# Score matmuls of a windowed attention layer read 32 rows instead of 128 zero-padded ones

## Chip, cores and metric

The kernel runs on all 8 cores of one Trainium2 chip. The metric is the device time of one execution in microseconds, taken on the slowest core; lower is better. Every core computes the whole first layer's attention by itself, so the part that changes is the same work on each of them.

## What is computed

The reference is a two-layer transformer with post-normalization over 2048 tokens of width 128: attention with a window, a feed-forward layer of 8 experts, causal attention, and a feed-forward layer of 32 experts. The change lies in the first attention alone, cut here to what matters:

```python
q = (x @ Wq.T + bq).reshape(b, H, s, D)          # H = 16 heads, D = 8, s = 2048
k = (x @ Wk.T + bk).reshape(b, H, s, D)
v = (x @ Wv.T + bv).reshape(b, H, s, D)
mask = (j >= i - W_SIZE) & (j < i + W_SIZE)      # W_SIZE = 128
scores = jnp.where(mask, jnp.einsum('bhid,bhjd->bhij', q, k), 0.0) * D ** -0.5
out = jnp.einsum('bhij,bhjd->bhid', jax.nn.softmax(scores, axis=-1), v)
```

Outside the window a score is 0 and not minus infinity, so the keys there still count in the softmax, each with the weight exp(-max).

## The kernel before, in words

The 2048 tokens are 16 tiles of 128. The 16 heads are worked through as 4 groups `g` of 4 heads `a`. A head has 8 dimensions, but takes 32 rows: queries and keys are split into a rounded and a remaining part for accuracy, and the copies of both parts make 3 blocks of 8 rows, with a fourth that carries the maximum (below). So one group fills 128 partitions, head `a` in the quadrant of partitions 32a to 32a+31. The stacked queries lie in `q_st` (three buffers, one for each of three groups in flight) and the stacked keys in `k_st` (one buffer).

A score is a contraction over the 32 rows of one head. The kernel before does it with all 128 rows: `k_own` holds, for each head of the group, a copy of the keys in which the rows of the other three heads are zero. VectorE (L569) and GpSimd (L382) each zero one of its two buffers at the start, and for each group SyncE copies four quadrants of `k_st` into it by DMA (L371), once the four copies of the keys (L537) are done. Two matmuls read it, 256 of each:

- `rows` (L450), one per query tile and head, gives scores with the queries on the partitions. VectorE takes the maximum over the window out of it (L599).
- `scores` (L468), one per key tile and head, gives scores with the keys on the partitions. ScalarE takes the exponential (L559), GpSimd zeroes what lies outside the window (L390, L394), and TensorE multiplies by the values (`values`, L484, in four column tiles of 32).

Both cover three neighbouring tiles, 384 columns. Between the two, the maximum is brought into the stacked queries ("shift" L455, "lift" L615), so that the second matmul gives the difference to the maximum at once.

The order is one written list, made by `layer0_steps`, and each engine walks it and does its part. A round is one tile: four times one `scores` step, one `rows` step and up to two side steps. Side steps are the values of two tiles earlier, the sums over keys outside the window ("rest", L497 to L501), the transposed results ("output", L506), and the stack of the next group: transposed input (`x`, L416, copied by L519), projections (L422, and L425 that adds the bias with a contraction over 2 rows; L524, L525 and L586 take them apart), and transposes of keys and queries (L431, copied by L537) and of values (L435, copied by L529; L440). The scores of a group run 12 tiles behind its rows, so in most rounds a `scores` and a `rows` step of one or of two groups alternate. Group 0 is stacked ahead of everything, group 1 while group 0 has only rows.

The `rows` steps and most side steps share three PSUM banks and the `scores` steps have three others (before the first scores, all eight are shared). A matmul into a bank waits until the engine that read it before is done, and what stands behind it on TensorE waits too. The wait is attached to the weight load of the matmul, listed as PEld. A step's wait is written by `left(step)`, which names the semaphore of the engine that frees its bank.

Of the kernel before, what the change touches and what calls it, by code (L numbers as in the profile page):

```python
# [12 lines left out]
F32 = mybir.dt.float32  # L13
# [7 lines left out]
P = 128  # L21
# [17 lines left out]
G0 = 4  # L39
# [227 lines left out]
def layer0_attention(chip):  # L267
# [7 lines left out]
    with ExitStack() as ctx:  # L275
# [8 lines left out]
        k_x = sb("a0_k_x", [P, C0, G0, CP0, D0])  # L284
        v_x = sb("a0_v_x", [P, C0, G0, D0])
        q_st = sb("a0_q_st", [P, QB0, S], F32R)
        k_st = sb("a0_k_st", [P, S], F32R)
        k_own = sb("a0_k_own", [P, 2, G0, S], F32R)
        vT = sb("a0_vT", [G0 * D0, S])
        v_pv = sb("a0_v_pv", [P, 2, T, G0, Q0])  # L290
        v1 = v_pv[:, :, :, :, 0:D0 + 1]
# [13 lines left out]

        s_load, s_x, s_const, s_zero = sem("load"), [sem(f"x{g}") for g in range(NG0)], sem("const"), sem("zero")
        s_bank = sem("bank")
        s_copy, s_free = sem("copy"), sem("free")  # L310
        s_lift = sem("lift")
        s_bias, s_own, s_neg, s_e0, s_vsum = sem("bias"), sem("own"), sem("neg"), sem("e0"), sem("vsum")
        s_st, s_exp, s_mask, s_pv, s_oT = sem("st"), sem("exp"), sem("mask"), sem("pv"), sem("oT")
        s_tot, s_rec, s_y, s_res = sem("tot"), sem("rec"), sem("y"), sem("res")
        ln = NormSems(chip, "a0")
# [35 lines left out]
        row_of_y = lambda n: chip.y[0:2, n * 3:(n + 1) * 3, :].rearrange("p t e -> p (t e)")  # L351
        bias_in, bias_hi = row_of_y(0), row_of_y(1)
        quadrant = lambda a: slice(a * Q0, (a + 1) * Q0)

        with nc.Block() as block:
            @block.sync
            def _(sp):
                rows = io["x"].rearrange("(t p) e -> p t e", p=P)
                sp.dma_start(chip.x[:, 0:G0, :], rows[:, 0:G0, :]).then_inc(s_x[0], 16)
                sp.dma_start(chip.const[:, :], io["const"]).then_inc(s_load, 16)  # L360
                sp.dma_start(wqkv[:, :], io["wqkv0"]).then_inc(s_load, 16)
                sp.dma_start(bias_in, io["bqkv0"]).then_inc(s_load, 16)
                for g in range(1, NG0):
                    sp.dma_start(chip.x[:, g * G0:(g + 1) * G0, :], rows[:, g * G0:(g + 1) * G0, :]).then_inc(s_x[g], 16)
                sp.wait_ge(s_zero, 2)
                for g in range(NG0):
                    sp.wait_ge(*left(("k", g, TB - 1)))
                    if g >= 2:
                        sp.wait_ge(s_st, (g - 1) * NT0)
                    for a in range(G0):  # L370
                        sp.dma_start(k_own[quadrant(a), g % 2, a, :].bitcast(F32), k_st[quadrant(a), :].bitcast(F32)).then_inc(s_own, 16)  # L371

            @block.gpsimd
            def _(pool):
                nc.gpsimd.memset(neg_ones[:, :].bitcast(F32), -1.0).then_inc(s_const, 1)
                nc.gpsimd.memset(q_x[:, :, :, CP0 - 1, :], 0.0).then_inc(s_const, 1)
                nc.gpsimd.memset(k_x[:, :, :, CP0 - 1, :], 1.0).then_inc(s_const, 1)
                nc.gpsimd.memset(chip.eps[:, :], EPS).then_inc(s_const, 1)
                nc.gpsimd.memset(neg_rows[:, :, :, :], 0.0).then_inc(s_const, 1)
                nc.gpsimd.memset(v_pv[:, :, :, :, D0 + 1:Q0], 0.0).then_inc(s_const, 1)  # L380
                nc.gpsimd.memset(v_pv[:, :, :, :, D0:D0 + 1], 1.0).then_inc(s_const, 1)
                nc.gpsimd.memset(k_own[:, 1, :, :].rearrange("p a s -> p (a s)").bitcast(F32), 0.0).then_inc(s_zero, 1)  # L382

                for g in range(NG0):
                    for kb in range(T):
                        lo, hi_t = window(kb)
                        pool.wait_ge(s_exp, g * NT0 + (kb + 1) * G0)
                        pr = probs[:, (g * T + kb) % PB0, :, :]
                        if lo < kb:
                            nc.gpsimd.affine_select(out=pr[:, :, 0:P], in_=pr[:, :, 0:P], compare_op=ALU.is_gt,  # L390
                                                    fill=0.0, base=0, pattern=[[0, G0], [1, P]],
                                                    channel_multiplier=-1).then_inc(s_mask, 1)
                        if hi_t > kb:
                            nc.gpsimd.affine_select(out=pr[:, :, 2 * P:], in_=pr[:, :, 2 * P:], compare_op=ALU.is_ge,  # L394
                                                    fill=0.0, base=0, pattern=[[0, G0], [-1, P]],
                                                    channel_multiplier=1).then_inc(s_mask, 1)
                norm_gpsimd(chip, pool, ln)

            @block.tensor
            def _(pe):  # L400
                pe.wait_ge(s_load, 48)
                pe.wait_ge(s_const, 7)
                for step in steps:
# [39 lines left out]
                    elif what == "rows":  # L443
# [1 line left out]
                        t, a = n // G0, n % G0  # L445
                        lo, hi_t = window(t)
                        if n == 0:
                            pe.wait_ge(s_own, (g + 1) * G0 * 16)
                            pe.wait_ge(*left(("q", g, TB - 1)))
                        nc.tensor.matmul(bank[:, 0:(hi_t - lo + 1) * P], q_st[:, g % QB0, t * P:(t + 1) * P],  # L450
                                         k_own[:, b, a, lo * P:(hi_t + 1) * P], start=True, stop=True).then_inc(s_bank, 1)
                    elif what == "shift":

                        pe.wait_ge(s_neg, 2 * (2 * g + n) + 2)
# [1 line left out]
                                            ident_bf[:, :]).then_inc(s_bank, 1)  # L456
                    elif what == "scores":

                        kb, a = n // G0, n % G0
                        lo, hi_t = window(kb)  # L460
                        u = g * NT0 + n
                        if a == 0:
                            pe.wait_ge(s_lift, g * T + hi_t + 1)
                        if score_before(u) is not None:
                            pe.wait_ge(s_exp, score_before(u) + 1)
                        else:
                            pe.wait_ge(*left(holder(score_bank(u), early if u < late_score else late)))
                        nc.tensor.matmul(ps[:, score_bank(u), (lo - kb + 1) * P:(hi_t - kb + 2) * P], k_own[:, b, a, kb * P:(kb + 1) * P],  # L468
                                         q_st[:, g % QB0, lo * P:(hi_t + 1) * P], start=True, stop=True).then_inc(s_st, 1)
                    elif what == "values":  # L470

                        kb = n
# [38 lines left out]
            def _(act):  # L511
                act.wait_ge(s_load, 48)
                nc.scalar.activation(bias_hi.bitcast(F32R), bias_in, ACT.Copy).then_inc(s_bias, 1)
                for step in steps:
# [16 lines left out]
                    elif what in ("k", "q"):  # L531
                        at = number[step]
                        act.wait_ge(s_bank, at + 1)
                        if what == "k" and g:
                            act.wait_ge(s_own, g * G0 * 16)
                        st = k_st[:, :] if what == "k" else q_st[:, g % QB0, :]
                        nc.scalar.activation(in_order(st)[:, n * TB:(n + 1) * TB, :], plain_bank(at).rearrange("p (c r) -> p c r", r=P),  # L537
                                             ACT.Copy).then_inc(s_copy, 1)
                    elif what == "shift":
                        at = number[step]  # L540
                        act.wait_ge(s_bank, at + 1)
                        if g:
                            act.wait_ge(s_lift, (g - 1) * T + (n + 1) * HALF0)
                        nc.scalar.activation(lifts[:, n, :], plain_bank(at)[:, 0:P // 2].bitcast(BF16), ACT.Copy).then_inc(s_copy, 1)
                    elif what == "outside":
                        act.wait_ge(s_neg, 2 * (2 * g + n) + 1)
                        if g:
                            act.wait_ge(*left(("rest", g - 1, n)))
                        tiles = slice(n * HALF0, (n + 1) * HALF0)
                        nc.scalar.activation(e0[:, tiles, :], neg_max[:, g % 2, tiles, :], ACT.Exp, scale=SCALE0).then_inc(s_e0, 1)  # L550
                    elif what == "scores":
                        kb, a = n // G0, n % G0
                        lo, hi_t = window(kb)
                        u = g * NT0 + n
                        cols = slice((lo - kb + 1) * P, (hi_t - kb + 2) * P)
                        if g * T + kb >= PB0:
                            act.wait_ge(s_pv, g * T + kb + 1 - PB0)
                        act.wait_ge(s_st, u + 1)
                        nc.scalar.activation(probs[:, (g * T + kb) % PB0, a, cols], ps[:, score_bank(u), cols], ACT.Exp, scale=SCALE0).then_inc(s_exp, 1)  # L559
                    elif what == "gather":  # L560
                        act.wait_ge(s_pv, g * T + min(TB * n + TB + 1, T))
                        if g or n >= 2:
                            act.wait_ge(*left(("output", g - (n < 2), (n - 2) % TB)))
                        nc.scalar.activation(oT[:, n % 2, :], ps[:, OUT_BANK + n % 2, :], ACT.Copy).then_inc(s_oT, 1)
# [1 line left out]

            @block.vector
            def _(dve):
                nc.vector.memset(k_own[:, 0, :, :].rearrange("p a s -> p (a s)").bitcast(F32), 0.0).then_inc(s_zero, 1)  # L569
                dve.wait_ge(s_load, 48)  # L570
                dve.wait_ge(s_const, 7)
                nc.vector.tensor_copy(ident_bf[:, :], chip.ident).then_inc(s_const, 1)
# [1113 lines left out]
```

## Time and profile before

| what | value |
|---|---|
| median of 3 runs | 791.12 us (791.1 to 791.57) |
| span of the profiled execution, slowest core (core 2) | 788.4 us |
| outside that span (median less span) | 2.7 us |
| spans of the 8 cores | 781.1 to 788.4 us |
| granted clock of TensorE, mean of core 2 | 0.939 |
| busy: TensorE matmuls, VectorE, ScalarE, GpSimd | 708.2, 498.9, 451.3, 273.4 us |
| 256 matmuls L468 / 256 matmuls L450, busy | 93.6 / 89.8 us |
| 256 row maxima L599, busy; idle before them | 133.5; 33.8 us |

The span runs from the first to the last instruction of one profiled execution. Busy times of matmuls overlap one another and their ends are modelled, so TensorE's 90% does not mean that it could do no more. A granted clock of 1.00 is 2.4 GHz, 0.50 is 1.2 GHz. "Idle before" is the time that an engine stood still just ahead of an instruction, with the instruction or transfer that ended it.

### The profile page before, as it was taken

The numbers are of one execution on the slowest core, as the hardware profiler recorded it, in microseconds if no ns is written. First come the engines' busy times: TensorE is split into PE (matmuls) and PEld (weight loads), VectorE is DVE, ScalarE is ACT, GpSimd is POOL, SyncE is SP. The second block draws the span as 40 slices with busy tenths as digits, with TensorE's granted clock in tenths as the row PEclk, the third lists the DMA queues.
The fourth block names the chain that finished last, engine by engine and source line by source line (L and its number), as shares of the span: only waits on it lengthen the run. The fifth ranks groups of instructions, "written<-read, shape, count | busy, mean of one in ns | idle before, by whom it ended". The sixth has DMA issues, their size and how long they took to land. (4 is left out here: it accounts for less than half of the span.)

```text
span 788.4 us, 10725 instructions; the slowest of 8 cores (781.1 to 788.4 us)
## 1 busy us (share of the span) xinstructions
PE 708.2 (90%) x3560; PEld 476.4 (60%) x3560; DVE 498.9 (63%) x1220; ACT 451.3 (57%) x870; POOL 273.4 (35%) x288
## 2 busy tenths in 40 slices
PE   5696999999999884999999999977899999999796
PEld 1564555656666544787778778755455455445585
DVE  5078667857899636778888888675556554221323
ACT  2643478568566664899999999763122222222552
POOL 5000223322334442224444344220144464554252
PEclk9868899999999996899999999976799999999899
DMA  4211000200200002300001000027000000000000
GB/s 92 54 21 34 0 1 1 55 2 2 54 2 1 2 2 77 91 4 26 31 30 32 31 30 1 1 84 264 1 0 1 0 1 0 1 0 1 1 0 8
DMA packets 11562, 20.50 MB, mean 26 GB/s; under 512 B 882, under 2 KB 6388, under 8 KB 10996
## 3 DMA queue, kind: packets, MB, share of 16 engines
q1 hardware_dynamic: 11508, 19.82, 9.1%
q8 instruction: 29, 0.48, 0.3%
q14 instruction: 25, 0.20, 0.1%
HBM read 15.49 MB, written 0.13 MB: 20 GB/s over the span
## 5 line engine op out<-in xcount | busy, mean ns | idle before, releaser
L599 DVE CUSTOM_DVE_ANT_0 ps<-ps,const 128x384 f32<-128x384 f32 (+1 forms) x256 | 133.5, 563 | 33.8 <-PE ps L450 32.9
L1005 DVE TENSOR_TENSOR f_hid_lo<-f_hid,f_hid_hi 128x512 fp32r<-128x512 f32 x128 | 128.4, 1036 | 32.8 <-ACT f_hid_hi L975 32.8
L559 ACT ACTIVATE a_probs<-ps 128x384 f32<-128x384 f32 (+1 forms) x256 | 109.3, 482 | 68.4 <-PE ps L468 67.4
L1395 ACT ACTIVATE a_probs<-ps 128x512 f32<-128x512 f32 x72 | 41.3, 573 | 142.1 <-PE ps L1329 110.3
L1265 POOL TENSOR_TENSOR a_total<-a_total,a_probs 128x512 f32<-128x512 f32 (+1 forms) x64 | 77.3, 1207 | 80.0 <-ACT a_probs L1395 79.8
L468 PE MATMUL ps<-a_q_st,a_k_own 128*128 128x384 f32 (+1 forms) x256 | 93.6, 387 | 5.0 <-DVE a_row_max L599 5.0
L450 PE MATMUL ps<-a_k_own,a_q_st 128*128 128x384 f32 (+1 forms) x256 | 89.8, 373 | 9.2 <-DMA a_k_own<-a_k_st 4.3
L970 ACT ACTIVATE f_hid<-ps,f_w 128x512 f32<-128x512 f32 x128 | 86.4, 675 | 5.2 <-PE ps L801 3.9
L390 POOL TENSOR_SCALAR_AFFINE_SELECT a_probs<-a_probs 128x512 f32<-128x512 f32 x60 | 39.6, 660 | 135.0 <-ACT a_probs L559 135.0
L881 POOL TENSOR_TENSOR f_yT<-f_yT,f_gated 128x512 f32<-128x512 f32 x32 | 43.2, 1351 | 123.7 <-DVE f_gated L1017 123.7
L975 ACT ACTIVATE f_hid_hi<-f_hid 128x512 fp32r<-128x512 f32 x128 | 81.0, 633 | 6.0
L1427 DVE TENSOR_REDUCE a_row_max<-ps 128x1 f32<-128x512 f32 (+3 forms) x80 | 47.6, 607 | 49.4 <-PE ps L1305 31.3
L1342 PE MATMUL ps<-a_probs,x 128*128 128x512 f32 (+1 forms) x144 | 74.1, 599 | 0.0
L468 PEld LDWEIGHTS ps<-a_q_st,a_k_own 128*128 128x128 f32 x256 | 47.9, 192 | 38.2 <-ACT a_probs L559 26.0
L450 PEld LDWEIGHTS ps<-a_k_own,a_q_st 128*128 128x128 f32 x256 | 49.8, 199 | 22.9 <-ACT a_vT L529 6.9
L394 POOL TENSOR_SCALAR_AFFINE_SELECT a_probs<-a_probs 128x512 f32<-128x512 f32 x60 | 38.7, 646 | 71.7 <-ACT a_probs L559 71.7
L484 PE MATMUL ps<-a_probs,a_v_pv 128*32 128x256 f32 (+2 forms) x704 | 53.6, 402 | 3.9 <-POOL a_probs L394 2.7
L799 PE MATMUL ps<-f_hid_hi,f_w_hi 128*128 128x512 f32 x128 | 51.0, 398 | 3.7 <-DVE f_hid_lo L1005 3.6
L1447 DVE RECIPROCAL a_rec<-ps 128x512 f32<-128x512 f32 x8 | 26.9, 3357 | 42.0 <-PE ps L1350 42.0
L799 PE MATMUL ps<-f_x_hi,f_w_hi 128*128 128x512 f32 x128 | 51.1, 399 | 1.3 <-ACTq L955 1.0
L800 PE MATMUL ps<-f_x_lo,f_w_hi 128*128 128x512 f32 x128 | 50.6, 395 | 0.0
L801 PE MATMUL ps<-f_x_hi,f_w_lo 128*128 128x512 f32 x128 | 50.6, 395 | 0.0
(219 smaller groups left out, 1391.1 us busy)
## 6 DMA issues: line engine op xcount, KB each, us to landing
f_w<-in_ffn SPq DMA_DIRECT2D x2, 3328.0 KB, 20.0
f_w<-in_ffn SPq DMA_DIRECT2D x8, 578.5 KB, 3.9
a_k_own<-a_k_st SPq DMA_DIRECT2D x16, 256.0 KB, 4.1
x<-in_x SPq DMA_DIRECT2D x4, 256.0 KB, 7.7
const<-in_const SPq DMA_DIRECT2D x1, 557.5 KB
a_wq<-in_wq SPq DMA_DIRECT2D x1, 512.0 KB, 9.5
a_wk<-in_wk SPq DMA_DIRECT2D x1, 512.0 KB, 10.6
a_wv<-in_wv SPq DMA_DIRECT2D x1, 512.0 KB, 10.4
```

What stands on the lines that cost most here:

```text
L450: nc.tensor.matmul(bank[:, 0:(hi_t - lo + 1) * P], q_st[:, g % QB0, t * P:(t + 1) * P], k_own[:, b, a, lo * P:(hi_t + 1) * P], start=True, ...
L468: nc.tensor.matmul(ps[:, score_bank(u), (lo - kb + 1) * P:(hi_t - kb + 2) * P], k_own[:, b, a, kb * P:(kb + 1) * P], q_st[:, g % QB0, lo * ...
L484: last = nc.tensor.matmul(ps[quadrant(a), OUT_BANK + o % 2, u % TB * P:(v % TB + 1) * P], v_pv[:, b, kb, a, :], probs[:, (g * T + kb) % PB ...
L559: nc.scalar.activation(probs[:, (g * T + kb) % PB0, a, cols], ps[:, score_bank(u), cols], ACT.Exp, scale=SCALE0).then_inc(s_exp, 1)
L599: nc.vector.tensor_tensor_reduce(out=sc, in0=sc, in1=chip.const[:, CONST_MASK + (lo - t + 1) * P:CONST_MASK + (hi_t - t + 2) * P], scale=1 ...
L799: nc.tensor.matmul(out, w_hi, x_hi, start=start, stop=False, **kw)
L800: nc.tensor.matmul(out, w_hi, x_lo, start=False, stop=False, **kw)
L970: nc.scalar.activation(hid[:, k, f, :], ps[:, f, :], ACT.Gelu_apprx_tanh, bias=w[:, b, E0_B1 + f:E0_B1 + f + 1]).then_inc(s_hid, 1)
L975: nc.scalar.activation(hid_hi[:, k, f, :], hid[:, k, f, :], ACT.Copy).then_inc(s_hi, 1)
L1005: nc.vector.tensor_tensor(hid_lo[:, k, f, :], hid[:, k, f, :], hid_hi[:, k, f, :].bitcast(F32), ALU.subtract).then_inc(s_lo, 1)
L1265: nc.gpsimd.tensor_tensor(sums, sums, probs[:, u % NPB, lo:], ALU.add).then_inc(s_total, 1)
L1342: nc.tensor.matmul(ps[:, MIX_BANK + m % 2, lo:], chip.x[:, kt, :], probs[:, n % NPB, lo:], start=kt == 0, stop=n == last_unit(m), skip_gro ...
```

## The change

The padded buffer goes, with its two memsets, its 16 copies by DMA and their two semaphores. `k_st` gets three buffers, as `q_st` has. Each score matmul takes 32 partitions, those of its head, of `k_st` and of `q_st`, so it is a tile of 32 rows and 128 columns in a quadrant of its own. The first `rows` step of a group waits for the copies of the keys by ScalarE, where it waited for the DMA. And the `scores` steps take the heads of a tile in the order 2, 3, 0, 1, so that a `scores` step and the `rows` step behind it never work on the same quadrant.

```diff
--- before.py
+++ after.py
@@ -284,8 +284,7 @@
         k_x = sb("a0_k_x", [P, C0, G0, CP0, D0])
         v_x = sb("a0_v_x", [P, C0, G0, D0])
         q_st = sb("a0_q_st", [P, QB0, S], F32R)
-        k_st = sb("a0_k_st", [P, S], F32R)
-        k_own = sb("a0_k_own", [P, 2, G0, S], F32R)
+        k_st = sb("a0_k_st", [P, QB0, S], F32R)
         vT = sb("a0_vT", [G0 * D0, S])
         v_pv = sb("a0_v_pv", [P, 2, T, G0, Q0])
         v1 = v_pv[:, :, :, :, 0:D0 + 1]
@@ -305,11 +304,11 @@
 
 
 
-        s_load, s_x, s_const, s_zero = sem("load"), [sem(f"x{g}") for g in range(NG0)], sem("const"), sem("zero")
+        s_load, s_x, s_const = sem("load"), [sem(f"x{g}") for g in range(NG0)], sem("const")
         s_bank = sem("bank")
         s_copy, s_free = sem("copy"), sem("free")
         s_lift = sem("lift")
-        s_bias, s_own, s_neg, s_e0, s_vsum = sem("bias"), sem("own"), sem("neg"), sem("e0"), sem("vsum")
+        s_bias, s_neg, s_e0, s_vsum = sem("bias"), sem("neg"), sem("e0"), sem("vsum")
         s_st, s_exp, s_mask, s_pv, s_oT = sem("st"), sem("exp"), sem("mask"), sem("pv"), sem("oT")
         s_tot, s_rec, s_y, s_res = sem("tot"), sem("rec"), sem("y"), sem("res")
         ln = NormSems(chip, "a0")
@@ -351,6 +350,7 @@
         row_of_y = lambda n: chip.y[0:2, n * 3:(n + 1) * 3, :].rearrange("p t e -> p (t e)")
         bias_in, bias_hi = row_of_y(0), row_of_y(1)
         quadrant = lambda a: slice(a * Q0, (a + 1) * Q0)
+        score_head = lambda n: (n + G0 // 2) % G0
 
         with nc.Block() as block:
             @block.sync
@@ -362,13 +362,6 @@
                 sp.dma_start(bias_in, io["bqkv0"]).then_inc(s_load, 16)
                 for g in range(1, NG0):
                     sp.dma_start(chip.x[:, g * G0:(g + 1) * G0, :], rows[:, g * G0:(g + 1) * G0, :]).then_inc(s_x[g], 16)
-                sp.wait_ge(s_zero, 2)
-                for g in range(NG0):
-                    sp.wait_ge(*left(("k", g, TB - 1)))
-                    if g >= 2:
-                        sp.wait_ge(s_st, (g - 1) * NT0)
-                    for a in range(G0):
-                        sp.dma_start(k_own[quadrant(a), g % 2, a, :].bitcast(F32), k_st[quadrant(a), :].bitcast(F32)).then_inc(s_own, 16)
 
             @block.gpsimd
             def _(pool):
@@ -379,7 +372,6 @@
                 nc.gpsimd.memset(neg_rows[:, :, :, :], 0.0).then_inc(s_const, 1)
                 nc.gpsimd.memset(v_pv[:, :, :, :, D0 + 1:Q0], 0.0).then_inc(s_const, 1)
                 nc.gpsimd.memset(v_pv[:, :, :, :, D0:D0 + 1], 1.0).then_inc(s_const, 1)
-                nc.gpsimd.memset(k_own[:, 1, :, :].rearrange("p a s -> p (a s)").bitcast(F32), 0.0).then_inc(s_zero, 1)
 
                 for g in range(NG0):
                     for kb in range(T):
@@ -445,10 +437,10 @@
                         t, a = n // G0, n % G0
                         lo, hi_t = window(t)
                         if n == 0:
-                            pe.wait_ge(s_own, (g + 1) * G0 * 16)
+                            pe.wait_ge(*left(("k", g, TB - 1)))
                             pe.wait_ge(*left(("q", g, TB - 1)))
-                        nc.tensor.matmul(bank[:, 0:(hi_t - lo + 1) * P], q_st[:, g % QB0, t * P:(t + 1) * P],
-                                         k_own[:, b, a, lo * P:(hi_t + 1) * P], start=True, stop=True).then_inc(s_bank, 1)
+                        nc.tensor.matmul(bank[:, 0:(hi_t - lo + 1) * P], q_st[quadrant(a), g % QB0, t * P:(t + 1) * P],
+                                         k_st[quadrant(a), g % QB0, lo * P:(hi_t + 1) * P], start=True, stop=True).then_inc(s_bank, 1)
                     elif what == "shift":
 
                         pe.wait_ge(s_neg, 2 * (2 * g + n) + 2)
@@ -456,17 +448,17 @@
                                             ident_bf[:, :]).then_inc(s_bank, 1)
                     elif what == "scores":
 
-                        kb, a = n // G0, n % G0
+                        kb, a = n // G0, score_head(n)
                         lo, hi_t = window(kb)
                         u = g * NT0 + n
-                        if a == 0:
+                        if n % G0 == 0:
                             pe.wait_ge(s_lift, g * T + hi_t + 1)
                         if score_before(u) is not None:
                             pe.wait_ge(s_exp, score_before(u) + 1)
                         else:
                             pe.wait_ge(*left(holder(score_bank(u), early if u < late_score else late)))
-                        nc.tensor.matmul(ps[:, score_bank(u), (lo - kb + 1) * P:(hi_t - kb + 2) * P], k_own[:, b, a, kb * P:(kb + 1) * P],
-                                         q_st[:, g % QB0, lo * P:(hi_t + 1) * P], start=True, stop=True).then_inc(s_st, 1)
+                        nc.tensor.matmul(ps[:, score_bank(u), (lo - kb + 1) * P:(hi_t - kb + 2) * P], k_st[quadrant(a), g % QB0, kb * P:(kb + 1) * P],
+                                         q_st[quadrant(a), g % QB0, lo * P:(hi_t + 1) * P], start=True, stop=True).then_inc(s_st, 1)
                     elif what == "values":
 
                         kb = n
@@ -531,9 +523,7 @@
                     elif what in ("k", "q"):
                         at = number[step]
                         act.wait_ge(s_bank, at + 1)
-                        if what == "k" and g:
-                            act.wait_ge(s_own, g * G0 * 16)
-                        st = k_st[:, :] if what == "k" else q_st[:, g % QB0, :]
+                        st = (k_st if what == "k" else q_st)[:, g % QB0, :]
                         nc.scalar.activation(in_order(st)[:, n * TB:(n + 1) * TB, :], plain_bank(at).rearrange("p (c r) -> p c r", r=P),
                                              ACT.Copy).then_inc(s_copy, 1)
                     elif what == "shift":
@@ -549,7 +539,7 @@
                         tiles = slice(n * HALF0, (n + 1) * HALF0)
                         nc.scalar.activation(e0[:, tiles, :], neg_max[:, g % 2, tiles, :], ACT.Exp, scale=SCALE0).then_inc(s_e0, 1)
                     elif what == "scores":
-                        kb, a = n // G0, n % G0
+                        kb, a = n // G0, score_head(n)
                         lo, hi_t = window(kb)
                         u = g * NT0 + n
                         cols = slice((lo - kb + 1) * P, (hi_t - kb + 2) * P)
@@ -566,7 +556,6 @@
 
             @block.vector
             def _(dve):
-                nc.vector.memset(k_own[:, 0, :, :].rearrange("p a s -> p (a s)").bitcast(F32), 0.0).then_inc(s_zero, 1)
                 dve.wait_ge(s_load, 48)
                 dve.wait_ge(s_const, 7)
                 nc.vector.tensor_copy(ident_bf[:, :], chip.ident).then_inc(s_const, 1)
```

No step moves in the written order. On SyncE's queue (the DMAs that it issues, in program order) the difference at the start of the program is one row for all 16 copies:

```order
 L362 DMA y<-in_bqkv 2x384
 L364 DMA x<-in_x 128x4x128 x3
-L371 DMA a_k_own<-a_k_st 32x2048 x16
 L355 UNCONDITIONAL_BRANCH
```

Between the loads of the input and the branch that ends the stage SyncE now issues nothing.

On TensorE, in group 1's second and third round, where the projections of group 2 stand among the score matmuls (L484 values, L468 scores, L450 rows, L422 and L425 projection), the rows before are

```order
L484 MATMUL ps<-a_probs,a_v_pv 32x128 x4
L468 MATMUL ps<-a_q_st,a_k_own 128x384
L450 MATMUL ps<-a_k_own,a_q_st 128x384
L422 MATMUL ps<-a_wqkv,xT 128x384
L425 MATMUL ps<-a_bias,a_neg_ones 128x384
L468 MATMUL ps<-a_q_st,a_k_own 128x384
L450 MATMUL ps<-a_k_own,a_q_st 128x384
L422 MATMUL ps<-a_wqkv,xT 128x384
L425 MATMUL ps<-a_bias,a_neg_ones 128x384
L468 MATMUL ps<-a_q_st,a_k_own 128x384
```

and of the change (L476 values, L460 scores, L442 rows, L414 and L417 projection)

```order
L476 MATMUL ps<-a_probs,a_v_pv 32x128 x4
L460 MATMUL ps<-a_q_st,a_k_st 128x384
L442 MATMUL ps<-a_k_st,a_q_st 128x384
L414 MATMUL ps<-a_wqkv,xT 128x384
L417 MATMUL ps<-a_bias,a_neg_ones 128x384
L460 MATMUL ps<-a_q_st,a_k_st 128x384
L442 MATMUL ps<-a_k_st,a_q_st 128x384
L414 MATMUL ps<-a_wqkv,xT 128x384
L417 MATMUL ps<-a_bias,a_neg_ones 128x384
L460 MATMUL ps<-a_q_st,a_k_st 128x384
```

The sequence is the same; each score matmul's operands are now a quadrant (the shapes shown are those of the outputs).

## Rows read from the trace of the kernel before

**Rows 1.** Busy time by stretches: stretch and length, then each engine's busy time, clock, DMA
```profile
core 2: us, PE busy (x) PEld busy (x) DVE busy (x) ACT busy (x) POOL busy (x), PEclk, DMA share, GB/s
33.20:51.70 18.50, 16.08 (x47) 9.77 (x48) 8.05 (x29) 4.25 (x14) 0.00 (x0) 0.50 0.01 1
51.70:74.00 22.30, 14.84 (x83) 11.15 (x82) 21.49 (x83) 11.11 (x14) 0.00 (x0) 0.88 0.22 47
105.50:109.60 4.10, 3.68 (x25) 2.13 (x24) 2.97 (x10) 3.87 (x7) 1.35 (x2) 1.00 0.02 4
159.30:164.10 4.80, 4.80 (x32) 2.61 (x30) 3.26 (x13) 3.47 (x13) 1.22 (x2) 1.00 0.00 0
233.30:262.00 28.70, 28.20 (x211) 18.18 (x210) 27.24 (x101) 18.45 (x48) 11.14 (x18) 1.00 0.00 1
262.00:297.00 35.00, 29.38 (x252) 16.34 (x252) 15.85 (x58) 24.14 (x60) 17.24 (x27) 1.00 0.01 2
```

**Rows 2.** Timeline of TensorE's matmuls at 222 us: start, length, line, idle before
```profile
222.33 0.34 PE L450 MATMUL ps<-a_k_own,a_q_st 128*128 128x384 f32 x1
222.50 0.34 PE L468 MATMUL ps<-a_q_st,a_k_own 128*128 128x384 f32 x1
```

**Rows 3.** Who waited for whom, 100 to 262 us: total us, times, longest
```profile
ACT a_probs L559 <- PE ps L468: 44.2, 57, 2.2
DVE ps L599 <- PE ps L450: 15.2, 38, 0.9
```

**Rows 4.** Timeline of weight loads (PEld) and matmuls (PE) around a projection, 161 us
```profile
161.50 0.18 PEld L425 LDWEIGHTS ps<-a_bias,a_neg_ones 2*128 2x128 f32 x1 [0.54 <-issue]
...
160.77 0.81 PE L422 MATMUL ps<-a_wqkv,xT 128*128 128x384 f32 x2
...
161.87 0.44 PE L468 MATMUL ps<-a_q_st,a_k_own 128*128 128x384 f32 x1
162.15 0.33 PE L450 MATMUL ps<-a_k_own,a_q_st 128*128 128x384 f32 x1
162.32 0.81 PE L422 MATMUL ps<-a_wqkv,xT 128*128 128x384 f32 x2
```

**Rows 5.** Timeline of TensorE's matmuls, 105.7 to 107.8 us: values, then transposes
```profile
105.76 0.85 PE L484 MATMUL ps<-a_probs,a_v_pv 128*32 128x384 f32 x8
106.54 0.44 PE L468 MATMUL ps<-a_q_st,a_k_own 128*128 128x384 f32 x1
...
107.00 1.04 PE L431 MATMUL ps<-const,a_k_x 128*128 128x128 f32 x8
107.79 0.42 PE L468 MATMUL ps<-a_q_st,a_k_own 128*128 128x384 f32 x1
```

**Rows 6.** Timeline of ScalarE and TensorE around the first row matmul
```profile
25.82 3.68 ACT L537 ACTIVATE a_q_st<-ps 128x512 fp32r<-128x512 f32 x4
29.30 3.60 ACT L529 ACTIVATE a_vT<-ps 32x512 f32<-32x512 f32 x4
34.69 0.60 ACT L519 ACTIVATE xT<-ps 128x512 f32<-128x512 f32 x1 [1.79 <-PE ps L416]
...
33.24 0.55 PE L450 MATMUL ps<-a_k_own,a_q_st 128*128 128x256 f32 x1 [4.33 <-DMA a_k_own<-a_k_st]
```

**Rows 7.** Timeline of TensorE's matmuls among the first rows, at half clock
```profile
44.47 0.69 PE L425 MATMUL ps<-a_bias,a_neg_ones 2*128 2x384 f32 x1
45.08 1.65 PE L450 MATMUL ps<-a_k_own,a_q_st 128*128 128x384 f32 x4
46.53 0.84 PE L422 MATMUL ps<-a_wqkv,xT 128*128 128x384 f32 x1
```

**Rows 8.** Timeline of weight loads in the first two projections
```profile
12.43 0.28 PEld L425 LDWEIGHTS ps<-a_bias,a_neg_ones 2*128 2x128 f32 x1 [1.08 <-DVE a_bias L574]
...
14.63 0.28 PEld L425 LDWEIGHTS ps<-a_bias,a_neg_ones 2*128 2x128 f32 x1 [1.08 <-issue]
```

**Rows 9.** Busy time ahead of and during a fall of the clock
```profile
66.80:70.20 3.40, 2.53 (x7) 0.96 (x6) 3.40 (x15) 0.00 (x0) 0.00 (x0) 1.00 0.00 0
70.20:77.10 6.90, 3.02 (x11) 2.79 (x12) 5.84 (x23) 1.73 (x5) 0.38 (x1) 0.51 0.00 0
```

## What the change is predicted to do, and why

> **What bounds the kernel now.** I read the busy time by stretches first [rows 1]. In 33.2 to 51.7 us, where the first score rows stand among the projections of the next head group, no engine but TensorE is busy (16.08 of 18.50) and its granted clock is 0.50, that is 1.2 GHz. In 51.7 to 74.0 it is VectorE that ends last (21.49 of 22.30), with one row maximum after another. From then on the kind of round decides: in a round that copies keys or queries of the next group (105.5 to 109.6) ScalarE is busy 3.87 of 4.10; in a round with two projections (159.3 to 164.1) TensorE 4.80 of 4.80; in the last group's rounds (233.3 to 262.0) VectorE 27.24 of 28.70. The tail (262.0 to 297.0) has scores alone and no engine full, ScalarE and GpSimd taking turns. So the 512 matmuls that the change touches stand last in few places.
>
> Then I read what these matmuls cost, in TensorE's timeline. Each is drawn 0.34 us long, but the durations overlap: in an unbroken run one starts 0.17 us after the other (222.33, 222.50) [rows 2]. I take 0.17 us as the price of one where TensorE is the bound. Third, the waits: from 100 to 262 us VectorE waits 15.2 us for L450 and ScalarE 44.2 us for L468 [rows 3]. These waits are an upper bound, for most of them end because the matmul itself had waited for a bank.
>
> **The price of changing the tile.** L425 contracts over 2 rows and so is a narrow matmul between 128-row ones. Its weight load stands idle 0.54 us and starts at 161.50, only 0.08 us before the end (161.58) of the 128-row matmul L422; the next 128-row matmul follows at 161.87, and the one after it 0.28 us later instead of 0.17 [rows 4]. So entering another tile shape costs 0.08 us of waiting for the end plus 0.11 us of uncovered weight load, about 0.20 us each time at 2.4 GHz. Where the shape does not change, the weight load is covered: eight transposes L431 start at 107.00 and the next L468 already at 107.79, though the transposes end at 108.04 [rows 5]. With a change of shape there L468 could load from 107.96 (0.08 before the end): 0.17 us of waiting behind a block of transposes, 0.28 with the 0.11 ahead of it.
>
> Do narrow tiles run side by side? Row tiles never do in this trace, as no two of different rows are neighbours. Column tiles do: eight passes of L484 over 384 columns (four heads, two passes each) take 0.78 us from their start to the next matmul (105.76 to 106.54) [rows 5], where two passes of L422 of the same width take 0.73 us (160.77 to 161.50) [rows 4]; four run in the time of one, and the six further passes add 0.05 us. Bounds for row tiles: 0.17 us for each further one (none side by side) and 0.01 us (all of them). I take 0.01, by the nearest row, L484. The Trainium skill (TensorE: Matmul & The Clock Gate, Part 3) says the same of row tiles, with starts some 4 ns apart; no run here shows it yet.
>
> **The change, part by part.** I count in the written order of the steps, once the first row matmul has come: 166 changes of tile shape before, 251 after, 85 more. Those around L484 stay. Those around L425 shrink to one, as the score matmuls behind it now have its shape; so do those around L440, a 32-row transpose. New are the ones on both sides of each block of 128-row transposes or of the "rest" matmuls L497 to L501.
>
> - *Start.* The first L450 waited 4.33 us [rows 6] for the copy into the padded buffer. Without it the queries are ready at 29.50 (25.82 plus 3.68) and L450 may go then. But ScalarE is in the copies L529 until 32.90, and the next step on the path is its copy L519 of the next x. That moves from 34.69 to 32.90, so 1.8 us come off and not 4.3. **-1.8**.
> - *33.2 to 51.7, at half clock.* From L425 at 44.47 through four row matmuls to L422 at 46.53 is 2.06 us [rows 7]. After it, L425 and four matmuls share one shape, three rows of heads lie beside it and one behind it: some 0.69 for L425 plus 0.3, about 0.95; saved 1.1. L440 loses two changes of shape of some 0.4 (twice the 0.20 at half the clock, an estimate): 0.7. **-1.8**, bounds 0 and -2.5. VectorE has idle time there to take it.
> - *Memsets.* VectorE's held up L574, which makes the bias row for the first L425. But that L425's weight load idles 1.08 us, and the next one, which waits for no engine, idles the same 1.08 us [rows 8]: both wait for the end of L422. Cost and gain **0**.
> - *Rounds with two projections.* Two such rounds have scores in them. From L425 at 161.50 to L422 at 162.32 is 0.82 [rows 4]; after it, 0.37 for L425 and the pair together plus 0.11 for the uncovered load: -0.34. The run of four behind the other L425 is 0.37+0.28+3x0.17 = 1.16 and becomes 0.37+0.17 = 0.54: -0.6. With 0.95 each and the earlier of the two partly at half clock: **-2.2**, bounds 0 and -3.
> - *Rounds that copy keys, queries and values.* Twelve of them. TensorE gains in runs of four (0.70 to 0.40) and loses 0.28 around the transposes. ScalarE's idle time, 4.10-3.87 = 0.23 [rows 1], is all there is to win; I take half, **-1.4**, bounds -2.8 and +3.4 (12 times 0.28).
> - *VectorE's rounds.* In 233.3 to 262.0 there is 1.46 us idle [rows 1]. The first L450 behind L484 comes 0.28 us earlier, beside its L468. With the two shorter stretches of this kind, **-1.5**, bounds 0 and -2.5.
> - *"Rest" and "output".* Eight blocks of "rest", TensorE ending last in them, each with 0.28 for two more changes: **+2.2**, bounds 0 and +5 with the output transposes of the tail.
> - *The copies' DMA* (16 of 256 KB) waited upon only at the start: **0** later.
>
> Sum: -1.8-1.8-2.2-1.4-1.5+2.2 = -6.5. The profiled span is 788.4 us and the median of the runs 791.12, so 2.7 lie outside the span; 788.4-6.5 = 781.9, and **784.6 us** as a run's time. What follows the stage waits for all engines and shifts as one.
>
> A rule speaks against the change: the Trainium skill (TensorEngine Tiling (Array Packing), Key Properties) says that a change of tiling mode drains TensorE. The rows of L425 agree, at 0.20 us. Were every one of the 85 new changes paid on the path, that alone would be 85x0.20 = 17 us; this is rival 2.
>
> **The rivals.**
> 1. *Only the start counts* (-3.6, **787.5 us**). ScalarE and VectorE end last nearly everywhere after 51.7 us, and banks are released no earlier. For it: 27.24 of 28.70 and 3.87 of 4.10. Against: TensorE at 4.80 of 4.80 in the projection rounds. Chance 0.20.
> 2. *Changes of shape on the path* (**796 us**, slower). Place: the rounds with transposes and "rest", where TensorE is busy 3.68 of 4.10 [rows 1]. If its real slack in a round is under 0.28, each block of transposes delays the scores behind it. Half of 17 us less the start's 3.6 gives +4.9. It decides from the point where more than some 20 new changes cannot be hidden. Chance 0.14.
> 3. *The clock falls* (**803 us**). It stands at 2.4 GHz in the stretches from 105.5 us on [rows 1]. At 70.2 it fell to 1.2 GHz for 6.9 us, after 3.4 us in which row matmuls came at VectorE's pace and TensorE was busy 2.53 of 3.40 [rows 9]. Matmuls side by side leave TensorE emptier. At half clock a TensorE-bound stretch loses half its time, 3.4 us; six such give +20-6.5. Against: the tail is no fuller (29.38 of 35.00) and kept its clock. Chance 0.08.
> 4. *Row tiles don't run side by side*, so the change doesn't do what it says: a pair still takes 0.34, and only switches change. Start -1.8 and the lost changes around L440 -0.7 and L425 -1.2 against +2.2 and a part of +3.4: about **792 us**. Chance 0.08.
>
> **How the numbers follow.** The forecast has 0.50; with its terms at their bounds it lies within 778 to 788.5. The range 775 to 796 takes in rivals 1 and 4, half of rival 2, and the terms beyond their bounds; left out are rival 3, the upper half of rival 2 and some 0.03 below. A measurement tells about 0.2% (1.6 us) from no change. Faster: 0.485 of the forecast, 0.176 of rival 1, 0.02 of the others, 0.68. Same: 0.09. Slower: 0.23.
>
> **What would show it.** In the changed profile: the first row matmul near 29.5 us and L519's copy near 32.9; a row matmul starting some 0.01 us after the score matmul ahead of it, where no bank holds it (if 0.17, rival 4); weight loads "issue"-idle ahead of transposes; the projection rounds near 3.9 us; VectorE's rounds still 2.4 us; the clock at 1.00 from 100 to 297. The end of the stage should lie near 290.5 instead of 297. If it lies above 297 with the clock at 1.00, the changes of shape were on the path; if the clock is below, rival 3.

## The result, and the profile after

The change is **slower**: 838.16 us in the median (836.7 to 843.96) against 791.32 for the kernel before on the same chip, a ratio of 1.060, with a 95% interval of 1.057 to 1.063. I had forecast 784.6, and the range ended at 796. Medians, ratios and intervals leave out executions in which the cores of one die show a lower clock than those of the other. The profiled span is 837.0 us against 788.4, so 48.6 us came in. The last exponential of the first layer starts 48.4 us later (341.4 instead of 293.0): all of it lies in the stage that the change touches.

What is new shows in one column. The clock rows of the two pages, before (40 slices of 19.7 us) and after (40 of 20.9 us), and the summary of after by die:

```profile
PEclk9868899999999996899999999976799999999899
PEclk9776569557756557769999999996599999999899
die 0 (median of its cores): 833.1 us, clock 0.839
die 1 (median of its cores): 831.3 us, clock 0.850
```

The mean clocks of the cores were 0.936 to 0.945 before and are 0.836 to 0.853 now, on both dies alike. Nearly all of slices 2 to 17 of after, the first layer's attention, are low. The busy time by stretches of after, to be held against [rows 1], and behind it the whole stage of before:

```profile
core 1: us, PE busy (x) PEld busy (x) DVE busy (x) ACT busy (x) POOL busy (x), PEclk, DMA share, GB/s
33.00:341.00 308.00, 279.72 (x1579) 138.66 (x1579) 193.36 (x690) 158.52 (x360) 73.98 (x119) 0.66 0.00 1
70.00:121.00 51.00, 47.12 (x218) 24.00 (x218) 27.91 (x102) 22.81 (x55) 9.35 (x15) 0.59 0.00 1
121.00:137.00 16.00, 14.44 (x115) 7.54 (x113) 11.79 (x41) 14.03 (x27) 5.12 (x8) 1.00 0.00 1
216.00:218.40 2.40, 1.89 (x25) 1.06 (x24) 2.33 (x8) 2.06 (x6) 1.27 (x2) 1.00 0.00 0
218.40:222.00 3.60, 3.25 (x30) 1.74 (x34) 3.60 (x14) 2.93 (x8) 1.28 (x3) 0.87 0.00 0
251.70:255.20 3.50, 3.09 (x26) 1.44 (x26) 2.84 (x10) 1.87 (x5) 1.22 (x2) 0.50 0.01 2
```
```profile
core 2: us, PE busy (x) PEld busy (x) DVE busy (x) ACT busy (x) POOL busy (x), PEclk, DMA share, GB/s
33.00:293.00 260.00, 235.99 (x1584) 150.66 (x1584) 190.72 (x692) 159.61 (x361) 74.59 (x119) 0.93 0.06 13
```

Over the stage's 308 us the granted clock is 0.66. As it has two levels (1.2 and 2.4 GHz), 0.34 below full means 0.68 of the time at half: 308 x 2 x 0.34 = 209 us. The kernel before, over its 260 us from 33 to 293, shows 0.93: 260 x 2 x 0.07 = 36 us. So **173 us more at half clock**. What one of them costs is read from two rounds of the last group: 2.40 us at full clock (216.00 to 218.40) and 3.50 at half (251.70 to 255.20). Each us at half clock thus loses (3.50 - 2.40)/3.50 = 0.31 us. 173 x 0.31 = 54, less the 4 that the start gained (a projection at 42.48 instead of 46.53, below), gives an estimate of +50; 48.6 was measured. The 0.31 comes from one kind of round, so the agreement is one of sums and not a price of each round.

Note the fall itself. In 218.40 to 222.00 VectorE is busy 3.60 of 3.60, so it is kept supplied, and yet the clock goes. TensorE's timeline ahead of it (start, length, line, idle before):

```profile
217.18 0.43 PE L460 MATMUL ps<-a_q_st,a_k_st 32*128 32x384 f32 x1
217.19 0.44 PE L442 MATMUL ps<-a_k_st,a_q_st 32*128 32x384 f32 x1
217.19 0.44 PE L460 MATMUL ps<-a_q_st,a_k_st 32*128 32x384 f32 x1
...
218.35 0.41 PE L460 MATMUL ps<-a_q_st,a_k_st 32*128 32x384 f32 x1 [0.48 <-ACT a_probs L549]
...
219.59 0.44 PE L460 MATMUL ps<-a_q_st,a_k_st 32*128 32x384 f32 x1
219.59 0.44 PE L442 MATMUL ps<-a_k_st,a_q_st 32*128 32x384 f32 x1
219.60 0.43 PE L460 MATMUL ps<-a_q_st,a_k_st 32*128 32x384 f32 x1
...
220.76 0.35 PE L460 MATMUL ps<-a_q_st,a_k_st 32*128 32x256 f32 x1 [0.35 <-ACT a_probs L549]
221.10 0.68 PE L442 MATMUL ps<-a_k_st,a_q_st 32*128 32x384 f32 x1
```

The row tiles do what the change says: three start within 0.01 us. Between the groups TensorE waits 0.48 and 0.35 us for ScalarE. From 221.10 a matmul of 384 columns takes 0.68 us instead of 0.44: the clock is at its lower level. Before, such rounds kept 1.00 with TensorE busy 28.20 of 28.70 [rows 1].

Then VectorE and ScalarE wait, as the waits of 100 to 305 us in after show, where [rows 3] had 44.2 and 15.2 for about the same rounds:

```profile
ACT a_probs L549 <- PE ps L460: 82.4, 58, 4.4
DVE ps L588 <- PE ps L442: 29.4, 41, 1.9
```

The waits name the score matmuls as late, and not why they are late. The clock stands in another view, and the experiments have to show that it is the reason.

### The profile page after: what moved, and what is told of

Its sections match the earlier page's. It is cut to its first block and busy times, and to the rows that moved or that the text cites. A ratio compares the mean times of both kernels' runs of the same rounds, so it can differ in the third digit from the quotient of the medians.

```text
span 837.0 us, 10692 instructions; the slowest of 8 cores (825.9 to 837.0 us)
## 1 busy us (share of the span) xinstructions
PE 753.7 (90%) x3560; PEld 465.4 (56%) x3560; DVE 493.8 (59%) x1219; ACT 450.9 (54%) x870; POOL 265.2 (32%) x287
## 5 line engine op out<-in xcount | busy, mean ns | idle before, releaser
L442 PE MATMUL ps<-a_k_st,a_q_st 32*128 32x384 f32 (+1 forms) x256 | 102.0, 551 | 6.8 <-ACT a_q_st L527 2.1
L460 PE MATMUL ps<-a_q_st,a_k_st 32*128 32x384 f32 (+1 forms) x256 | 89.5, 529 | 10.9 <-ACT a_probs L549 5.4
L460 PEld LDWEIGHTS ps<-a_q_st,a_k_st 32*128 32x128 f32 x256 | 42.1, 239 | 74.3 <-ACT a_probs L549 35.4
L476 PE MATMUL ps<-a_probs,a_v_pv 128*32 128x256 f32 (+2 forms) x704 | 76.4, 545 | 3.5 <-POOL a_probs L386 2.8
L442 PEld LDWEIGHTS ps<-a_k_st,a_q_st 32*128 32x128 f32 x256 | 47.0, 241 | 22.9 <-DVE a_row_max L588 8.8
```

The lines of the kernel that those rows point to most:

```text
L442: nc.tensor.matmul(bank[:, 0:(hi_t - lo + 1) * P], q_st[quadrant(a), g % QB0, t * P:(t + 1) * P], k_st[quadrant(a), g % QB0, lo * P:(hi_t ...
L476: last = nc.tensor.matmul(ps[quadrant(a), OUT_BANK + o % 2, u % TB * P:(v % TB + 1) * P], v_pv[:, b, kb, a, :], probs[:, (g * T + kb) % PB ...
```

## The experiments

Three theories could give 47 us. **A**: with score matmuls of 32 rows the granted clock falls, and it is the clock that costs. **B**: the 85 new changes of tile shape lie on the path, at any clock. **C**: something else in the change, the order of the heads or the padded buffer and its copies.

**One part alone: 32 rows, with the buffer kept.** The kernel before, both score matmuls cut to the head's rows; nothing else.

```diff
-  nc.tensor.matmul(..., q_st[:, g % QB0, t * P:(t + 1) * P],
-                   k_own[:, b, a, lo * P:(hi_t + 1) * P], ...)
+  nc.tensor.matmul(..., q_st[quadrant(a), g % QB0, t * P:(t + 1) * P],
+                   k_own[quadrant(a), b, a, lo * P:(hi_t + 1) * P], ...)
...
```

> The kernel before with one edit: both score matmuls take only the head's 32 rows of the padded buffer; the buffer, its memsets, its copies and the old order of the heads stay. Theory A (the 32-row matmuls let the granted clock fall to 1.2 GHz, and the stage then runs at half clock): as slow as the changed kernel, 833 to 845 us, mean clock 0.83 to 0.86, about 200 us of the first stage at half clock. Theory B (the 85 new changes of tile shape cost on the path at any clock, and the clock falls as a consequence): also 833 to 845 us. Theory C (it is the new order of heads, or the buffer that went, and not the 32 rows): 789 to 793 us, clock 0.94.

Measured: 865.63 us, ratio 1.0946 (1.0927 to 1.0965). The whole loss, and more, without C's parts; C is out by this run, while A and B had both expected 833 to 845 and **missed**. Its stage, in the columns of the stretches above (the same in all further rows of stages):

```profile
33.00:372.00 339.00, 311.99 (x1584) 158.40 (x1583) 191.79 (x692) 160.45 (x362) 74.59 (x119) 0.60 0.05 10
```

339 x 2 x 0.40 = 271 us at half clock; 235 more than before, x 0.31 = 73, and 75 was measured. TensorE is busy 311.99 of 339.00 (0.92) here and 235.99 of 260.00 (0.91) before: the two clocks can't be told from that column. Why it is worse than after is argued, not shown: this run also keeps the copies by DMA. But in the old order of heads a score matmul and its neighbour often have the same rows, and run one behind the other. TensorE's timeline in this run:

```profile
251.26 0.58 PE L468 MATMUL ps<-a_q_st,a_k_own 32*128 32x256 f32 x1
251.64 0.52 PE L450 MATMUL ps<-a_k_own,a_q_st 32*128 32x384 f32 x1
```

These are 0.38 us apart; in after 0.01. No run has the narrow tiles of after in the old order, so what the order is worth there stays open.

**Half of it: 64 rows.** As the last, with the half of the array that holds the head.

```diff
+  half = lambda a: slice(a // 2 * 2 * Q0, (a // 2 + 1) * 2 * Q0)
...
+  nc.tensor.matmul(..., q_st[half(a), ...], k_own[half(a), ...], ...)
```

> The kernel before with both score matmuls on 64 rows of the padded buffer, those of the head and of its neighbour, whose rows are zero. There are more changes of tile shape than in the changed kernel, since the 2-row and 32-row matmuls L425 and L440 now differ from the score matmuls too. Theory A: the granted clock lies between (0.86 to 0.93) and so does the time, 797 to 828 us. Theory B: at least as slow as the changed kernel, 838 us or more, at whatever clock. Theory C: 789 to 793 us.

Measured: 827.26 us, 1.0469 (1.0451 to 1.0486), clock between the two others. Stage:

```profile
33.00:332.00 299.00, 277.16 (x1584) 151.76 (x1584) 191.79 (x692) 159.83 (x362) 73.77 (x119) 0.77 0.05 12
```

299 x 2 x 0.23 = 138 us at half clock, 102 more than before, x 0.31 = 32; 37 was measured. A graded answer, as A has it: 128, 64 and 32 rows give 0.93, 0.77 and 0.60 in the stage. B had expected 838 us or more here, as this kernel has more changes of shape than after; that was missed.

**The order of heads alone.** The kernel before with heads 2, 3, 0, 1 in the scores.

```diff
+  score_head = lambda n: (n + G0 // 2) % G0
...
-  kb, a = n // G0, n % G0
+  kb, a = n // G0, score_head(n)
```

> The kernel before with one part of the change alone: the scores steps take the heads in the order 2, 3, 0, 1; all matmuls keep the 128 padded rows. Theory A and theory B alike: no difference, 790 to 792.5 us, clock 0.94. If it is slower or faster by over 2 us, a part of the changed kernel's time belongs to the order itself.

Measured: 790.6 us, 0.9996 (0.9986 to 1.0005), with the clock at 0.93 in the stage. With 128 rows the order costs nothing; with the first run, C falls.

**Twice the changes of shape, and no narrow scores.** The kernel before, with 44 matmuls of 32 rows and 4 columns, each ahead of a block of 128-row matmuls that follows scores: 88 changes more.

```diff
+  if last_what in ("rows", "scores") and what in ("x", "k", "q", "v", "shift", "rest", "output"):
+      nc.tensor.matmul(bank[:, 0:4], chip.const[0:32, 0:P], chip.const[0:32, 0:4], start=True, stop=True)
```

> The kernel before with added changes of tile shape: a 32-row matmul of 4 columns in each of the 44 places where 128-row side steps follow score matmuls, so 88 more changes of tile shape (the changed kernel has 85 more); the score matmuls keep their 128 rows, and what the added matmuls write is overwritten. Theory A: each change costs at most the 0.20 us read from the trace, part of it hidden: 792 to 808 us, clock 0.92 or more. Theory B: the changes explain the loss of 47 us: 825 to 840 us.

Measured: 802.76 us, 1.0153 (1.0133 to 1.0174), the clock unmoved:

```profile
33.00:307.00 274.00, 254.98 (x1672) 164.19 (x1671) 191.27 (x692) 160.80 (x361) 73.90 (x119) 0.93 0.06 13
```

11.6 us for 88 changes is 0.13 us each, with the small matmuls themselves. So B's price is real, but at that price 85 of them cost 11 us and not 47, and they don't lower the clock. After itself shows a stretch in which they cost nothing on balance: 121.00 to 137.00, rounds with transposes and copies at clock 1.00, takes 16.00 us, and the same rounds before took 16.10 (115.8 to 131.9).

**Giving the clock back with fillers.** After, with three 128-row matmuls of up to 384 columns into the score bank ahead of each key tile's first score (64 places), or with six. They add work and the scores overwrite it.

```diff
+  for _ in range(3 if n % G0 == 0 else 0):
+      nc.tensor.matmul(ps[:, score_bank(u), ...], q_st[:, g % QB0, kb * P:(kb + 1) * P],
+                       k_st[:, g % QB0, lo * P:(hi_t + 1) * P], start=True, stop=True)
```

> The changed kernel with added work: ahead of the first score matmul of each tile (64 places) three 128-row matmuls of 384 columns into the same bank, whose result the real one overwrites. That is 64 blocks with two more changes of tile shape each. Theory A: the clock stands higher (over 0.90) and the time falls below the changed kernel's in spite of the work, 790 to 815 us. Theory B: each block costs about 0.8 us of TensorE time (0.40 for two changes, 0.45 for the work), part of it on the path: 845 to 885 us.

> As the kernel with three added matmuls, but six in each of the 64 places (about 1.3 us of TensorE time at 2.4 GHz in each). Theory A: the clock stands at 0.94 or more as in the kernel before; the time lies at 785 to 815 us, set by the added work. Theory B: 870 us or more.

Measured: 838.3 us (1.0583, 1.0529 to 1.0637) and 850.99 us (1.0762, 1.074 to 1.0783). Both expectations of time were **missed**, by A as by B. Stages of three and of six:

```profile
33.00:345.00 312.00, 285.40 (x1733) 152.58 (x1733) 194.04 (x685) 159.59 (x349) 70.86 (x114) 0.79 0.00 1
```
```profile
33.00:355.00 322.00, 294.41 (x1972) 175.85 (x1972) 193.40 (x690) 165.16 (x361) 73.47 (x120) 0.90 0.00 1
```

The clock comes back, 0.66 to 0.79 to 0.90, and the time does not: the fillers wait for the bank with the score behind them, and bring two changes of shape each time. A filler that costs what it gives back is no test. I needed one that changes no shape.

**Zero weights in the shape of the values.** After, with four more matmuls in each block of values: 128 rows, 32 columns of zeros as weights, accumulated on the same output, to which they add 0. Then eight of them, and four of 128 columns only.

```diff
+  for _ in range(1):
+      for a in range(G0):
+          last = nc.tensor.matmul(ps[quadrant(a), OUT_BANK + o % 2, ...], zeros[:, :],
+                                  probs[:, (g * T + kb) % PB0, a, ...], start=False, stop=False, ...)
```

> The changed kernel with added work that changes no tile shape: each group of four values matmuls is followed by four more of the same size whose weights are zero (they add 0 to the same bank). That is some 0.65 us of TensorE time per tile at 2.4 GHz, 64 tiles, 42 us if all of it is on the path. Theory A: the clock stands higher than the changed kernel's 0.84, and the stretches that reach 2.4 GHz take back more than the added work costs: 800 to 832 us. Theory B: the work adds to the path and the clock gives nothing: 840 to 880 us.

> The changed kernel with twice the added work of the kernel with zero-weight values matmuls: eight more in each place, adding 0 (about 1.3 us of TensorE time per tile). Theory A: the clock is near that of the kernel before (under 60 us of the first stage at 1.2 GHz), but the clock has little left to give back, so the second portion of work shows as added time: 830 to 865 us, slower than with one portion (821). Theory B: 860 us or more.

> The changed kernel with a smaller portion: the four added zero-weight values matmuls take 128 columns instead of up to 384 (about 0.2 us of TensorE time per tile). Theory A: between 82 and 208 us of the first stage at 1.2 GHz, and a time between 800 and 838 us. If what decides is not the amount of 128-row work but any added work, about as with the full portion: 815 to 825 us. Theory B: 840 us or more.

Measured: 821.16 us (1.0374, 1.0344 to 1.0405), 849.28 us (1.0735, 1.0697 to 1.0773) and 816.76 us (1.031, 1.0279 to 1.0341). Stages of four, of eight and of four short ones:

```profile
33.00:329.00 296.00, 262.26 (x2267) 136.48 (x2267) 196.31 (x690) 158.60 (x361) 74.07 (x119) 0.86 0.01 1
```
```profile
33.00:355.00 322.00, 288.52 (x3007) 152.56 (x3008) 199.61 (x697) 159.10 (x364) 75.20 (x120) 0.93 0.01 2
```
```profile
33.00:325.00 292.00, 261.25 (x2267) 146.44 (x2267) 195.06 (x690) 158.22 (x360) 73.53 (x118) 0.79 0.01 1
```

Here is the test that A needed: **more work, and 17 us (four) or 21 us (four short ones) faster than after.** B, which had 840 us or more for both, falls. The 20 us from 240 in after, and in the run with four zero-weight matmuls:

```profile
240.00:260.00 20.00, 18.46 (x121) 8.04 (x121) 14.48 (x52) 9.40 (x23) 5.68 (x10) 0.50 0.01 2
```
```profile
240.00:260.00 20.00, 17.23 (x194) 9.09 (x185) 16.04 (x55) 9.48 (x24) 6.16 (x10) 1.00 0.01 2
```

At 1.00 TensorE issues 194 matmuls instead of 121 (64 of them the added ones), and VectorE does 16.04 us of work instead of 14.48. The four short ones also meet the expectation's other reading, that any added work does as well (815 to 825 us): in time it can't be told from A, though the clock is lower, 0.79 against 0.86. Eight of them bring the stage to 0.93, as before the change, and still take 849 us. I put that down to the added work on the path; no run separates it from a price of the narrow tiles themselves. None of these beats the kernel before: the zeros take the place of the padding, and the padding was cheaper.

**The start alone.** What was left of the forecast: only the first 12 of the 256 row matmuls narrow (group 0's first three tiles), straight from the keys that ScalarE has just copied; all others wait for the padded buffer as before. ScalarE's later key copies wait for these twelve.

```diff
+  early_rows = g == 0 and t < 3
+  if n == (3 * G0 if g == 0 else 0):
+      pe.wait_ge(s_own, (g + 1) * G0 * 16)
   if n == 0:
-      pe.wait_ge(s_own, (g + 1) * G0 * 16)
+      pe.wait_ge(*left(("k", g, TB - 1)))
...
+  if early_rows:
+      nc.tensor.matmul(..., q_st[quadrant(a), ...], k_st[quadrant(a), lo * P:(hi_t + 1) * P], ...)
...
+  act.wait_ge(*left(("rows", 0, 3 * G0 - 1)))
```

> The kernel before, in which only the row matmuls of the first three tiles of the first group (12 of 512) take 32 rows, straight from the stacked keys, and so don't wait for the copies by DMA; all else keeps the 128 padded rows. Theory A: the gain at the start is real and does not touch the clock later: 2 to 5 us faster than the kernel before, 786 to 789 us, clock 0.93 or more. Theory B allows the same. If the start's gain is given back in the stretch in which VectorE takes maxima: 790 to 792 us.

Measured: **787.60 us, 0.9956 (0.9943 to 0.9969): it beats both kernels.** The stage keeps its clock:

```profile
33.00:292.00 259.00, 234.22 (x1579) 149.04 (x1579) 189.90 (x690) 160.71 (x364) 74.79 (x119) 0.93 0.06 13
```

The first row matmuls of tiles 0, 1 and 2 start at 30.7, 37.8 and 42.7 us; before it was 33.2 [rows 6], 40.5 and 46.2. This is what my rival 1 had priced (787.5).

## Why the prediction was wrong, step by step

- **The step that failed is the clock: the sum has no term for it, and rival 3, which has one, got too small a size and chance.** That the clock falls is what happened. I gave it 0.08, six episodes of 3.4 us lost, 20 us in all; it was 173 us more at half clock at 0.31 us each, 54 us. The reason I gave, that matmuls side by side leave TensorE emptier, did not hold: TensorE stayed as busy, and where neighbours ran 0.38 us apart instead of side by side the clock was lower still (0.60). What I held against it, "the tail is no fuller (29.38 of 35.00) and kept its clock", read the busy share in time of 128-row matmuls as if it carried over to narrow ones. It doesn't: 0.92 of the time busy with narrow scores went with a clock of 0.60 in the stage, 0.91 with 128-row ones with 0.93. My rows of the clock were all from stretches with 128-row score matmuls [rows 1, 9], so they couldn't have shown this; that should have widened the range, not closed the case. Two sums are off besides, though neither reaches 838: rival 3's own terms give 805 us and not 803, and the forecast's terms at their upper bounds give 797.7 and not 788.5.
- **Start, -1.8: right.** The first row matmul starts at 29.63 (forecast 29.5) and the copy of the next x at 32.72 (forecast 32.9, before 34.69 [rows 6]). TensorE's timeline there, and among the first rows, which answers to [rows 7]:

```profile
29.63 0.35 PE L442 MATMUL ps<-a_k_st,a_q_st 32*128 32x256 f32 x1 [0.40 <-ACT a_q_st L527]
...
41.54 0.68 PE L417 MATMUL ps<-a_bias,a_neg_ones 2*128 2x384 f32 x1
41.55 1.00 PE L442 MATMUL ps<-a_k_st,a_q_st 32*128 32x384 f32 x4
42.48 1.65 PE L414 MATMUL ps<-a_wqkv,xT 128*128 128x384 f32 x2
```

- **33.2 to 51.7, -1.8: right as far as it can be read.** From L417 to L414 is 0.94 us; I had 0.95, and 2.06 before. That projection starts 4.05 us earlier than before (42.48, 46.53 [rows 7]), where the two terms had 3.6 together; the part for L440 has no row of its own. It was at half clock before too, so nothing was to be lost there.
- **Row tiles side by side, 0.01 us: right**, as 217.18 and 217.19 above. The Trainium skill (TensorE: Matmul & The Clock Gate, Part 3) has some 4 ns from start to start; the trace's 0.01 us agrees as far as its digits go.
- **A change of shape, 0.20 us: somewhat high.** 0.13 us each over 88 changes in a run, clock unmoved. The Trainium skill (TensorEngine Tiling (Array Packing), Key Properties) says that a change of tiling mode drains TensorE; that number fits it. Rival 2's mechanism exists, but at 85 x 0.13 = 11 us it is a quarter of the loss. The 85 is itself high: it is counted from the start of the program, and takes L435 as a full tile, which the trace prints as 128*32. Counted by the printed shapes it is 68, and 81 in that run: 0.14 us each, some 10 us.
- **Rounds that copy keys, queries and values, -1.4: about nothing.** 16.00 for 16.10 us at full clock, in some four of the twelve rounds.
- **VectorE's rounds, -1.5: undone by the clock.** At 1.00 a round takes 2.40 us; at 0.50 it takes 3.50, of which VectorE is busy 2.84, so it is no longer the bound. The rounds with two projections (-2.2) and "rest" (+2.2) ran largely at half clock and can't be read against their terms.
- **Memsets and the copies' DMA, 0:** nothing in the runs speaks against it. The run with the buffer kept and 32 rows differs from after in the order of heads too, so it doesn't price the buffer.

**What stays open.** What exactly the clock answers to: in these runs several things changed together, and I name none of them as its rule. And what the row-tiled kernel would take at full clock without added work: no run had that. Narrow rows behind the later projections, with the padded buffer for the rest, were not tried.

## What to carry to other kernels

A contraction padded with zeros to the full array looks like waste, but in this stage, bound by other engines for the most part, the padded matmuls went with a clock of 0.93; taking the padding away brought 0.66 and cost 6%. Before narrowing the tiles of a stage, ask what the granted clock of that stage rests on, try it in one place first, and look at the clock column before the waits: the waits name the matmul, the clock said why. Narrow tiles are worth their while where the wait they remove is real and the clock is at half already, as at this kernel's start (-0.4% for 12 matmuls).

## What the runs showed of the hardware

- The clock in the stage went by the rows of the score matmuls: 0.93, 0.77 and 0.60 for 128, 64 and 32, with 791, 827 and 866 us, though TensorE was busy 0.91, 0.93 and 0.92 of the time.
- Matmuls whose weights are all zero raised the clock too: 0.66 to 0.86 with four in a block of values, 0.93 with eight.
- A us at half clock cost 0.31 us in two rounds of this stage and not 0.5. The other engines' instructions kept their length: an exponential took 494 ns at 0.50 and at 1.00, a row maximum 590 and 588 ns (the two stretches from 240). That one number gave the loss of the three slower runs without added work within 5 us: 73 (75 measured), 32 (37) and 50 (48.6).
